# Replication of delta in batches of four PSUM banks, shared banks for the norms and the result, the residual added by VectorE, and a new instruction order in an adaLN + gated-state + mixture-of-experts kernel

## The chip, the cores and the metric

One Trainium2 chip, one core. The metric is the device time of one execution in microseconds (us). The kernel before takes 754.2 us (median of three runs, 753.36 to 754.99).

## The reference

8,192 tokens of 128 features pass two sublayers, each behind a layer norm with a learned scale and shift:

```python
h = layernorm(x) * (1 + ca) + sa
# attention sublayer, per token, with D = 128 features and N = 16 states:
lifted  = tanh(relu(h @ Wl1 + bl1) @ Wl2 + bl2)
x_trans = relu(concat([h, lifted]) @ Wf1 + bf1) @ Wf2 + bf2
Bm, Cm  = x_trans @ W2 + b2, x_trans @ W3 + b3
delta   = softplus(x_trans @ W1 + b1)
dA      = exp(-celu(delta[d] * A[d, n]))
h_new   = dA * state_init[d, n] + x_trans[d] * delta[d] * Bm[n]
out[d]  = sum_n Cm[n] * h_new[d, n]
x = x + ga * out
h = layernorm(x) * (1 + cb) + sb
# second sublayer: each token goes to the best of 8 experts (128 -> 512 -> 128, gelu)
x = x + gb * gate * expert(h)
```

The sum over n splits in two: a *first term* with dA (16 x 128 exponentials of exponentials per token) and a *second term*, x_trans * delta * sum_n(Bm*Cm).

## The kernel before, in words

The program has two stages. The **chunk stage** handles 16 chunks of 512 tokens: first sublayer, second norm, routing, and a scatter of each token's row to the region of its expert in DRAM. The **tile stage** then runs 72 tiles of 128 rows through the experts. The change touches the chunk stage, and of the tile stage one name of a PSUM bank (`y_banks`).

A chunk's steps are small closures, one engine instruction or a few each, that wait on semaphores and signal one when done. The order of an engine's instructions is set by a table of slots (`TENSOR_SLOTS`, `SCALAR_SLOTS`, `VECTOR_SLOTS`, `POOL_SLOTS`, lines 91 to 112): a chunk owns 16 slots, a step at slot 20 of chunk n is issued in the *turn* of chunk n+1, one at slot -28 in the turn of chunk n-2. `pipeline` sorts what falls into a turn by slot and issues it. So a turn of an engine mixes chunks n-2 to n+3, and a waiting instruction holds up all that is sorted behind it on its engine. I write step[+2] for the step of chunk n+2 in the turn of chunk n.

The steps by their chain, with the lines of the kernel before: `normed` (L925) normalises x, `turn` (L659) transposes it into PSUM, `h1` (L514), `z1` (L665), `a1` (L519), `z2` (L669), `tanh_in` (L937), `tanh_1..3` (L525 to L533), `z3` (L679 and L680, two products), `a3` (L540), `z4` (L684), `x_trans` (L546), `z5` (L688), `softplus_in`, `softplus_1`, `softplus_2`, `softplus_out` (L942, L556, L560, L951) give delta; `zc` (L692) and `c_rep` (L552) give C. For the first term `reps` (L714) copies 8 features of delta to 16 state rows each by a selection product, 16 groups of 128 rows per chunk, each a 32-row product of a quadrant; ScalarE's `exp_1` (L568) and VectorE's `arg` (L980) read each group's bank, `exp_2` (L575) takes two groups at a time, GpSimd's `weighed` (L1203) multiplies them by C, and `summed` (L722, four steps of four products) adds up the states. The second term is `zb` (L698), `cb` (L964), `s` (L703), `dx` (L957), `second_term` (L973). `first_term` (L987) joins both, `turn_o` (L731, L732) transposes the result back while an identity product adds x in the same bank, `x1` (L581) copies it out, the second norm follows (`norm2`, ScalarE's `ln_var2` and `rstd2`, `normed2` L1024, `turn_h2` L741, `h2` L598, `back_h2` L747, `rows_h2` L1030), then `logits` (L754 to L759), the choice of an expert, `ranks` (L765 to L774), `gate_rows` (L1083), `place_1..3`, and GpSimd's `send` (L1214), four indirect DMAs per chunk.

PSUM has eight banks of 128 x 512. Before, three of them (`ps_d`) take the replicated delta in batches of 3, 3, 3, 3, 2 and 2 groups; `ps_2` serves `turn`, `zb` and `s`; `ps_o` the first term; `ps_x` the result and the second norm; `ps_0` and `ps_1` the other products. A batch of `reps` waits until `arg` has read every bank that it overwrites:

```python
BATCHES = ((0, 1, 2), (3, 4, 5), (6, 7, 8), (9, 10, 11), (12, 13), (14, 15))
last = max(g for g in range(-NG, batch[0]) if BANK[g % NG] in [BANK[i] for i in batch])
e.wait_ge(arg_ready, NG * c.n + last + 1)
```

`x1` waits in both kernels for the DMAs of the `send` of two chunks earlier, since it writes the same half of `row`.

Of the kernel before, what the change touches and what calls it, by code (L numbers as in the profile page):

```python
# [94 lines left out]
SCALAR_SLOTS = dict(  # L95
    exp_1=(1.75, 1.86, 1.98, 5.11, 5.12, 5.13, 6.68, 6.69, 6.7, 9.23, 9.24, 9.25, 11.28, 11.29, 14.19, 15.14),
    exp_2=(2.86, 5.28, 5.9, 8.58, 10.79, 11.93, 15.1, 15.55), h1=-29.6, a1=-27.56, tanh_1=-24.07, tanh_2=-23.37,
    tanh_3=-21.19, a3=-20, x_trans=-16.48, softplus_1=-15.38, softplus_2=-14.26, c_rep=-12.27, x1=21.39,
    ln_var2=23.61, rstd2=25.01, h2=28.81, probs=40.01)
# [49 lines left out]
def build(nc, a, out):  # L149
    with ExitStack() as ctx:  # L150
# [77 lines left out]
        dx = sb("dx", [P, CH])  # L228
# [66 lines left out]
        ps_2 = ps("ps_2")  # L295
        ps_d = [ps("ps_d0"), ps("ps_d1"), ps("ps_d2")]
# [194 lines left out]
        def _(e):  # L491
# [17 lines left out]
            def chunk_steps(c):  # L509
                def h1():  # L510
                    e.wait_ge(xn_turned, c.n + 1)
                    e.wait_ge(cols_ready, c.n + 1)
# [49 lines left out]
                def exp_1(i):  # L562
# [14 lines left out]
                def x1():  # L577
                    e.wait_ge(o_turned, c.n + 1)
# [713 lines left out]
```

## Time and profile before

| | us |
|---|---|
| median of three runs | 754.2 (753.36 to 754.99) |
| the profiled execution | 755.04 |
| its span, first to last instruction | 752.6 |
| around the span | 2.44 |
| mean granted TensorE clock | 0.861 of full speed |

The chunk stage takes about the first 590 us, the tile stage the rest. In the page and in the answers of the trace, PE is TensorE (PEld its weight loads), DVE VectorE, ACT ScalarE, POOL GpSimd. The granted clock is 1.00 at 2.4 GHz and 0.50 at 1.2 GHz. A product of float32 shows as two matmul instructions, so "x2" is one step and "x6" a batch of three groups.

### The profile page before, as it was taken

How to read it: one execution, taken by the hardware profiler on the slowest of the kernel's cores; microseconds unless marked ns; L12 is line 12 of the kernel's file. 1: busy time of each engine (PE TensorE's matmuls, PEld its weight loads, DVE VectorE, ACT ScalarE, POOL GpSimd, SP SyncE). 2: the span in 40 equal slices, each digit the busy share in tenths (PEclk: the TensorE clock that was granted, in tenths of full speed). 3: DMA queues.
4: the chain of work that ended last, by engine and by line, in shares of the span. 5: the costliest groups of instructions: out<-in, count | busy, mean ns of one | idle time of the engine just before them, and what ended most of it. 6: DMA issues, size and time to landing. Idle time of an engine off the chain costs nothing.

```text
span 752.6 us, 12891 instructions
## 1 busy us (share of the span) xinstructions
PE 621.4 (83%) x3444; PEld 335.2 (45%) x3444; DVE 514.1 (68%) x1535; ACT 505.1 (67%) x995; POOL 450.7 (60%) x268
## 2 busy tenths in 40 slices
PE   2667789889898898998989988897675499999994
PEld 2321234233442334333333433332224498999993
DVE  3786776686867767577685776866645466876683
ACT  1327778787787878778787787876641366666662
POOL 0004565686776866768776686776873145755573
PEclk9969979898797988979888798896765699999997
DMA  8900000010010100101011010110101535444440
GB/s 271 351 23 1 0 1 0 1 42 30 15 42 0 42 18 24 42 0 42 1 41 42 0 42 0 43 42 1 43 21 64 140 110 144 135 122 125 121 122 6
DMA packets 25309, 43.48 MB, mean 58 GB/s; under 512 B 5676, under 2 KB 17711, under 8 KB 25152
## 3 DMA queue, kind: packets, MB, share of 16 engines
q1 hardware_dynamic: 18880, 26.32, 12.0%
q0 software_dynamic: 6400, 16.82, 6.2%
q8 instruction: 12, 0.20, 0.1%
q14 instruction: 17, 0.14, 0.1%
HBM read 24.74 MB, written 18.91 MB: 58 GB/s over the span
## 4 chain that ended last, share of the span: by engine, by line
PE 64%; ACT 11%; DVE 9%; issue 8%; POOL 3%; DMA 3%; SPq 1%; DVEq 0%; ACTq 0%; POOLq 0%
PE ps_d L714 14%; PE ps L798 8%; PE ps_o L722 5%; PE ps L679 4%; PE ps L703 4%; ACT u L568 3%; DVE u L980 3%; PE ps L680 3%; ACT u L575 3%; PE ps L669 2%; PE ps L665 2%; PE ps L688 2%; DMA rows<-row,slot 2%; PE ps_o L808 2%; PE ps L808 2%
## 5 line engine op out<-in xcount | busy, mean ns | idle before, releaser
L1203 POOL TENSOR_TENSOR u<-u,crep 128x1024 f32<-128x1024 f32 x128 | 302.1, 2365 | 192.8 <-ACT u L575 191.0
L980 DVE SCALAR_TENSOR_TENSOR u<-ps_d,a_pos,u 128x512 f32<-128x512 f32 x256 | 181.1, 746 | 102.4 <-ACT u L568 101.1
L568 ACT ACTIVATE u<-ps_d,a_neg 128x512 f32<-128x512 f32 x256 | 160.1, 686 | 61.5 <-PE ps_d L714 60.3
L714 PE MATMUL ps_d<-delta,consts 32*128 32x512 f32 x512 | 132.7, 751 | 38.7 <-DVE u L980 38.5
L575 ACT ACTIVATE u<-u 128x1024 f32<-128x1024 f32 x128 | 135.4, 1058 | 9.0 <-DVE u L980 8.2
L1223 POOL DMA_INDIRECT out_dram<-u x72 | 84.7, 1176 | 72.9 <-DVE u L1187 46.4
L627 ACT ACTIVATE u<-ps,x_in 128x128 f32<-128x128 f32 x288 | 82.4, 369 | 50.5 <-PE ps L798 48.0
L798 PE MATMUL ps<-u,x_in 128*128 128x128 f32 x576 | 78.2, 280 | 7.8 <-issue 6.5
L714 PEld LDWEIGHTS ps_d<-delta,consts 32*128 32x128 f32 x512 | 34.6, 211 | 107.6 <-DVE u L980 72.1
L1214 POOL DMA_INDIRECT rows<-row,slot x64 | 63.8, 997 | 28.0 <-issue 16.4
L798 PEld LDWEIGHTS ps<-u,x_in 128*128 128x128 f32 x576 | 71.7, 196 | 8.9 <-issue 7.3
L722 PE MATMUL ps_o<-u,hsel 128*32 128x512 f32 x512 | 71.2, 633 | 1.8 <-POOL u L1203 1.8
L1165 DVE COPY x_in<-ffn 128x644 f32 x72 | 35.8, 497 | 12.9 <-DVE u L1177 2.9
L1187 DVE TENSOR_TENSOR u<-u 128x128 f32<-128x128 f32 x72 | 21.1, 292 | 23.0 <-issue 20.7
L703 PE MATMUL ps<-cb,eighth 128*128 128x512 f32 x32 | 31.9, 1098 | 4.6 <-DVE cb L964 4.6
L679 PE MATMUL ps<-h1t,wf 128*128 128x512 f32 x32 | 31.1, 1072 | 0.3 <-issue 0.2
L620 ACT ACTIVATE u<-ps_d 128x128 f32<-128x128 f32 x72 | 21.1, 293 | 15.0 <-PE ps_d L790 15.0
L688 PE MATMUL ps<-xt,w 128*128 128x512 f32 x32 | 18.8, 670 | 14.9 <-ACT xt L546 14.9
L790 PE MATMUL ps_d<-consts,u 128*128 128x128 f32 x72 | 20.2, 280 | 12.8 <-DMA u<-rows 12.8
L1169 DVE COPY x_in<-ffn 128x512 f32 x72 | 30.4, 422 | 0.0
L722 PEld LDWEIGHTS ps_o<-u,hsel 128*32 128x32 f32 x512 | 10.4, 110 | 44.6 <-issue 36.0
L540 ACT ACTIVATE a<-ps,bf_all 128x512 f32<-128x512 f32 x16 | 11.0, 687 | 26.7 <-PE ps L680 20.9
(175 smaller groups left out, 1028.9 us busy)
## 6 DMA issues: line engine op xcount, KB each, us to landing
u<-rows SPq DMA_DIRECT2D x72, 192.5 KB, 2.5
ffn<-ffn_W_dram SPq DMA_DIRECT2D x2, 2048.0 KB, 19.6
x_in<-x_dram SPq DMA_DIRECT2D x1, 3584.0 KB, 13.6
rows<-pad SPq DMA_DIRECT2D x8, 192.5 KB, 5.4
out_dram<-u POOLq DMA_INDIRECT x72, 2.9
rows<-row,slot POOLq DMA_INDIRECT x64, 2.8
consts<-consts_dram SPq DMA_DIRECT2D x1, 760.0 KB, 4.9
x_in<-x_dram SPq DMA_DIRECT2D x2, 256.0 KB, 3.4
```

Of the source, the lines that this page charges most:

```text
L568: e.activation(u[:, k, qd, :], ps_d[BANK[i]][:, :], ACT.Exp, scale=a_neg[:, NK * qd + k:NK * qd + k + 1]).then_inc(e_ready, 1)
L575: e.activation(two, two, ACT.Exp, scale=-1.0, bias=1.0).then_inc(g_ready, 1)
L627: ins = e.activation(hid[:, t.q % 2, f, :], (ps_0, ps_1)[t.q % 2][:, f * P:(f + 1) * P], ACT.Gelu, bias=w1s[:, t.q % 4, F + f:F + f + 1])
L679: e.matmul(ps_1[:, :], wf1[:, 0, :], h1t[:, :], start=True, stop=False)
L703: e.matmul(ps_2[:, :], eighth[:, :], cb[:, :], start=True, stop=True).then_inc(s_ready, 1)
L714: e.matmul(ps_d[BANK[i]][:, :], sel[rows_of, i // NQ, :], delta[rows_of, c.q, :], start=True, stop=True).then_inc(rep_ready, 1)
L722: ins = e.matmul(ps_o[32 * qd:32 * qd + 32, :], hsel[:, NK * qd + k, :], u[:, k, qd, :], start=(k == 0), stop=(k == NK - 1))
L798: ins = e.matmul((ps_0, ps_1)[t.q % 2][:, f * P:(f + 1) * P], w1s[:, t.q % 4, f * P:(f + 1) * P], xst[:, t.q % 2, :], start=True, stop=True)
L980: e.scalar_tensor_tensor(out=u[:, k, qd, :], in0=ps_d[BANK[i]][:, :], scalar=a_pos[:, g:g + 1], in1=u[:, k, qd, :], op0=ALU.mult, op1=ALU. ...
L1203: e.tensor_tensor(u[:, k, q0:q1, :], u[:, k, q0:q1, :], crep[:, c.q, :].unsqueeze(1).broadcast_to([P, q1 - q0, CH]), ALU.mult)\
L1214: e.indirect_dma_start(rows, bass.IndirectOffsetOnAxis(ap=slot[:, c.q, j:j + 1], axis=0), row[:, c.q, j, :], None, bounds_check=last_row, ...
L1223: e.indirect_dma_start(out, bass.IndirectOffsetOnAxis(ap=xs[:, t.q, ROW - 1:ROW].bitcast(U32), axis=0), ys[:, t.q, :], None, bounds_check= ...
```

## The change

1. A fourth bank `ps_d3` takes the place of `ps_2`. `reps` runs in four batches of four groups, one per bank and per quadrant of rows, each after all four `arg` of the batch before.
2. `turn` moves from `ps_2` to `ps_x`: first and second norm share a bank. `turn` waits for `rows_h2` of three chunks earlier (`AHEAD`), `turn_o` for `h1` of three chunks later.
3. `zb` and `s` move from `ps_2` to `ps_o`. `zb` waits for the second norm's `newton_3` of the chunk before, `summed` for `second_term` of its own chunk.
4. `turn_o` only transposes (four instructions for 16); a new VectorE step `residual` adds x in PSUM, and `x1` waits for it.
5. `xt` and `dx` become double buffers.
6. New slots for all steps, and tables of slots for what runs once (statistics of the first norm, modulation). In the sort of a turn `summed` of all four moves to the next turn, `send` from chunk n-2 to chunk n-3, and `send` stands behind `weighed_7` of chunk n-1. The statistics of the first norm, which all stood ahead of the turn of chunk 0, are spread from there to the turn of chunk 2, in five groups for four.

The core of the diff:

```diff
 TENSOR_SLOTS = dict(
-    reps=(-0.31, 3.5, 7.27, 8.44, 11.92, 13.68), summed=(13.82, 15.34, 16.04, 18.43), turn=-31.4, z1=-28.72,
-    z2=-28.27, z3=-19.36, z4=-17.72, z5=-17.41, zb=-8.05, zc=-13.79, s=-6.02, turn_h2=29.52, back_h2=31.05,
-    logits=37.43, ranks=41.1, turn_o=(19.98, 21, 21.01, 21.07))
+    reps=(1.31, 3.18, 8.04, 10.76), summed=(17.44, 17.72, 17.73, 17.74), turn=-34.04, z1=-29.77, z2=-24.33, z3=-21.18,
+    z4=-19.28, z5=-15.09, zb=11.27, zc=-13.45, s=13.45, turn_h2=27.49, back_h2=29.16, logits=39.69, ranks=41.23,
+    turn_o=20.88)
...
+    exp_1=(1.18, 4, 4.01, 4.02, 4.88, 4.89, 6.07, 6.97, 9.6, 9.61, 10.38, 10.39, 11.89, 12.27, 12.58, 14.04),
+    exp_2=(4.29, 5.95, 7.05, 7.06, 11.18, 11.79, 14.45, 15.65), h1=-30.21, a1=-27.77, tanh_1=-23.88, tanh_2=-21.39,
+    tanh_3=-20.81, a3=-19.38, x_trans=-17.38, softplus_1=-15.8, softplus_2=-15.59, c_rep=-11.61, x1=22.55,
+    ln_var2=26.82, rstd2=26.94, h2=29.89, probs=39.1)
...
+    arg=(3.6, 4.91, 5.01, 5.02, 5.41, 5.42, 7.24, 7.25, 8.81, 9.84, 10.29, 10.3, 11.88, 11.89, 15.28, 15.29),
+    norm2=(24.35, 24.36, 26.59, 26.84, 26.85), normed=-34.49, cols_copy=-29.87, tanh_in=-25.52, softplus_in=-15.07,
+    softplus_out=-12.44, dx=-11.59, cb=11.9, second_term=15.49, first_term=21.16, residual=21.23, normed2=27.8,
...
+VECTOR_ONCE = dict(
...
+    -21.97, -17.37, -17.36, -15.89), clamp_gb=(-10.18, -10.17, -10.16, -4.53, 1.07), ln1_stats=(-45.84, -28.46,
+    -14.81, -2.94, -2.93, 3.05, 7.89, 13.85, 19.35, 20.26, 21.17, 21.18, 29.41, 32.68, 37.99, 38.95),
...
 POOL_SLOTS = dict(
-    weighed=(-5.23, -3.5, 0.33, 4.54, 5.05, 5.06, 5.82, 5.83), send=40.05)
+    weighed=(10.04, 12.94, 13.69, 13.7, 13.71, 22.48, 22.49, 24.3), send=57.89)
...
-        ps_2 = ps("ps_2")
-        ps_d = [ps("ps_d0"), ps("ps_d1"), ps("ps_d2")]
+        ps_d = [ps("ps_d0"), ps("ps_d1"), ps("ps_d2"), ps("ps_d3")]
...
                 def x1():
-                    e.wait_ge(o_turned, c.n + 1)
+                    e.wait_ge(x1_here, c.n + 1)
...
                     e.wait_ge(xn_ready, c.n + 1)
-                    if c.has(2):
-                        e.wait_ge(y2_ready, c.n - 1)
+                    if c.has(AHEAD + 1):
+                        e.wait_ge(h2_ready, c.n - AHEAD)
...
-                        ins = e.transpose(ps_2[:, j * P:(j + 1) * P], xn[:, j, :], ident)
+                        ins = e.transpose(ps_x[:, j * P:(j + 1) * P], xn[:, j, :], ident)
...
                 def zb():
-                    if not c.static() or c.n + 1 < NCH:
-                        e.wait_ge(h1_ready, c.n + 2)
-                    e.matmul(ps_2[:, :], w2r[:, :, :].rearrange("p n d -> p (n d)"), xt[:, :],
+                    e.wait_ge(xt_ready, c.n + 1)
+                    e.wait_ge(rstd2_done, c.n)
+                    e.matmul(ps_o[:, :], w2r[:, :, :].rearrange("p n d -> p (n d)"), xt[:, c.q, :],
...
-                def reps(batch):
-                    if batch == BATCHES[0]:
+                def reps(k):
+                    if k == 0:
                         e.wait_ge(delta_ready, c.n + 1)
...
+                    if k or c.has(1):
+                        e.wait_ge(arg_ready, NG * c.n + NQ * k)
+                    else:
+                        e.wait_ge(gb_here, 2)
+                    for qd in range(NQ):
+                        rows_of = slice(32 * qd, 32 * qd + 32)
+                        e.matmul(ps_d[qd][:, :], sel[rows_of, k, :], delta[rows_of, c.q, :],
                                  start=True, stop=True).then_inc(rep_ready, 1)
...
                     if k == 0:
-                        e.wait_ge(rstd2_done, c.n)
+                        e.wait_ge(y2_ready, c.n + 1)
...
-                    e.matmul(ps_x[:, j * P:(j + 1) * P], ident, x_of(c, j), start=True, stop=False)
-                    ins = e.matmul(ps_x[:, j * P:(j + 1) * P], o[:, j * P:(j + 1) * P], ident,
-                                   start=False, stop=True)
...
+                def turn_o():
+                    e.wait_ge(o_ready, c.n + 1)
+                    e.wait_ge(h2_ready, c.n)
+                    e.wait_ge(h1_ready, min(c.n + AHEAD + 1, NCH) if c.static() else c.n + AHEAD + 1)
+                    for j in range(J):
+                        ins = e.transpose(ps_x[:, j * P:(j + 1) * P], o[:, j * P:(j + 1) * P], ident)
+                    ins.then_inc(o_turned, 1)
...
+                def residual():
+                    e.wait_ge(o_turned, c.n + 1)
+                    x = (x_in[:, c.n, :] if c.static() else
+                         x_in[:, bass.ds(c.n, 1), :].rearrange("p o t -> p (o t)"))
+                    e.tensor_tensor(ps_x[:, :], ps_x[:, :], x, ALU.add).then_inc(x1_here, 1)
```

## Rows read from the trace of the kernel before

**Rows 1.** The page, busy us and share of the span, TensorE:

```profile
PE 621.4 (83%) x3444; PEld 335.2 (45%) x3444; DVE 514.1 (68%) x1535; ACT 505.1 (67%) x995; POOL 450.7 (60%) x268
```

**Rows 2.** Busy time by stretch: span, PE, PEld, DVE, ACT, POOL, granted clock, DMA, GB/s:

```profile
250.00:283.00 33.00, 29.76 (x148) 11.64 (x147) 24.46 (x65) 27.16 (x42) 24.20 (x15) 0.90 0.08 31
283.00:316.00 33.00, 29.59 (x141) 12.08 (x140) 22.93 (x63) 25.52 (x40) 23.14 (x13) 0.84 0.07 26
580.00:752.60 172.60, 140.95 (x1239) 139.15 (x1238) 116.53 (x383) 96.18 (x361) 89.07 (x76) 0.93 0.40 112
```

**Rows 3.** The instructions of line 987, `first_term`: ns min/median/max, first and last start:

```profile
L987 DVE SCALAR_TENSOR_TENSOR o<-ps_o,mod_t,y x16: 743/751/752, 94.0 to 561.9; 128x512 f32<-128x512 f32 x16
```

**Rows 4.** Timeline of PE in two turns: start us, us, engine, line, instruction, [idle before]:

```profile
285.24 0.38 PE L731 MATMUL ps_x<-x_in,consts 128*128 x2
...
287.02 0.31 PE L754 MATMUL ps<-br,row 128*128 128x32 f32 x2
...
288.15 1.13 PE L714 MATMUL ps_d<-delta,consts 32*128 32x512 f32 x6
289.22 1.12 PE L698 MATMUL ps<-xt,w2r 128*128 128x512 f32 x2
292.15 1.13 PE L714 MATMUL ps_d<-delta,consts 32*128 32x512 f32 x6 [1.81 <-DVE u L980]
294.06 0.62 PE L765 MATMUL ps<-base,row 128*128 128x32 f32 x2 [0.77 <-DVE oh L1066]
...
294.90 2.05 PE L703 MATMUL ps<-cb,eighth 128*128 128x512 f32 x2
...
298.89 2.08 PE L679 MATMUL ps<-h1t,wf 128*128 128x512 f32 x2
...
304.93 1.07 PE L722 MATMUL ps_o<-u,hsel 128*32 128x512 f32 x8
...
335.18 0.60 PE L741 MATMUL ps_x<-consts,xn 128*128 128x128 f32 x4
```

**Rows 5.** Busy time by stretch, PE alone, a slow stretch of the fill (PE, clock):

```profile
69.00:72.30 3.30, 3.30 (x8) 0.51 0.01 2
```

**Rows 6.** Busy time by stretch, all engines, a slow stretch (columns as in rows 2):

```profile
294.20:304.20 10.00, 10.00 (x32) 4.25 (x34) 6.75 (x20) 6.07 (x9) 5.92 (x3) 0.50 0.00 0
304.20:324.80 20.60, 18.03 (x101) 7.30 (x97) 14.29 (x34) 17.20 (x28) 15.74 (x9) 1.00 0.10 38
```

**Rows 7.** Timeline of ACT, four neighbours without idle time (columns as in rows 4):

```profile
291.87 1.06 ACT L575 ACTIVATE u<-u 128x1024 f32<-128x1024 f32 x1
292.81 0.63 ACT L529 ACTIVATE th<-th 128x512 f32<-128x512 f32 x1
293.33 0.18 ACT L591 ACTIVATE ps_o<-lnv 128x4 f32<-128x4 f32 x1
293.43 1.84 ACT L568 ACTIVATE u<-ps_d,a_neg 128x512 f32<-128x512 f32 x3
```

**Rows 8.** Timeline of DVE, three `arg` in a row:

```profile
290.03 2.07 DVE L980 SCALAR_TENSOR_TENSOR u<-ps_d,a_pos,u 128x512 f32<-128x512 f32 x3
```

**Rows 9.** Groups by line and shape: an add of PSUM and SBUF:

```profile
L1177 DVE TENSOR_TENSOR u<-ps_x,x_in 128x128 f32<-128x128 f32 x18 | 5.1, 284 | 0.6 <-PE ps_x L808 0.6
```

**Rows 10.** Timeline of POOL, one `send` (four DMAs) and the next `weighed`:

```profile
311.71 1.02 POOL L1214 DMA_INDIRECT rows<-row,slot  x1
...
316.59 2.38 POOL L1203 TENSOR_TENSOR u<-u,crep 128x1024 f32<-128x1024 f32 x1
```

**Rows 11.** Timelines: the last DMA of a `send` (POOL), and `x1`, which waited for it:

```profile
535.36 0.98 POOL L1214 DMA_INDIRECT rows<-row,slot  x1 [0.30 <-issue]
...
539.47 0.60 ACT L581 ACTIVATE row<-ps_x 128x512 f32<-128x512 f32 x1 [1.99 <-DMA rows<-row,slot]
```

**Rows 12.** The fill: DVE's statistics of the first norm, and PE's wait for `cb`:

```profile
37.04 0.86 DVE L882 BATCH_NORM_STATS2 stats<-x_in 128x6 f32<-128x128 f32 x4
...
49.30 2.08 PE L703 MATMUL ps<-cb,eighth 128*128 128x512 f32 x2 [4.57 <-DVE cb L964]
```

**Rows 13.** The instructions of line 925, `normed`: ns min/median/max:

```profile
L925 DVE TENSOR_SCALAR xn<-x_in,moments x64: 331/342/2445, 6.2 to 460.9; 128x128 f32 x40, 128x128 f32<-128x128 f32 x24
```

More of the change, by code:

```diff
@@ L95 @@
+    turn_o=20.88)
 SCALAR_SLOTS = dict(
[L96 to L99, printed above, removed]
+    exp_1=(1.18, 4, 4.01, 4.02, 4.88, 4.89, 6.07, 6.97, 9.6, 9.61, 10.38, 10.39, 11.89, 12.27, 12.58, 14.04),
@@ new lines @@
+    softplus_out=-12.44, dx=-11.59, cb=11.9, second_term=15.49, first_term=21.16, residual=21.23, normed2=27.8,
+    rows_h2=30.23, largest=39.4, compare=39.89, score=40.19, best=40.47, choice=41.07, denominator=40.56, gate=42.08,
+    gate_rows=42.48, tokens=33.15, place_1=43.42, place_2=42.65, place_3=44.01)
+TENSOR_ONCE = dict(
+    columns=-33.61, gate_rows=(-31.44, -27.22))
+SCALAR_ONCE = dict(
+    silu=-34.59, ln1_log=(-36.69, -22.49, -9.42, 4.21, 42.97), ln1_exp=(-35.79, -22.25, -8.15, 5.21, 45.89))
@@ L611, in chunk_steps @@
                     x1=x1, ln_var2=ln_var2, rstd2=rstd2, h2=h2, probs=probs)
-            ln1 = [(at + 0.5 * i, lambda g=g, step=step: step(g)) for g, at in enumerate((-36, -22, -15.5, -3.5))
-                   for i, step in enumerate((ln1_log, ln1_exp))]
-            pipeline(e, chunk_steps, once=[(-32.5, silu_exp)] + ln1, **CHUNKS)
+            once = placed(
+                SCALAR_ONCE, silu=silu_exp, ln1_log=[lambda g=g: ln1_log(g) for g in range(len(LN1))],
+                ln1_exp=[lambda g=g: ln1_exp(g) for g in range(len(LN1))])
+            pipeline(e, chunk_steps, once=once, **CHUNKS)
             def turned(t):
@@ L646, in gate_rows @@
                 for b in range(B // 2):
-                    ins = e.matmul((ps_o, ps_x)[half][:, b * D:(b + 1) * D], sc_rep[:, half * B // 2 + b, :],
+                    ins = e.matmul(ps_d[1 + half][:, b * D:(b + 1) * D], sc_rep[:, half * B // 2 + b, :],
                                    wmod[:, 5, :], start=True, stop=True)
@@ L702, in s @@
                     e.wait_ge(cb_ready, c.n + 1)
-                    e.matmul(ps_2[:, :], eighth[:, :], cb[:, :], start=True, stop=True).then_inc(s_ready, 1)
-                def reps(batch):
-                    if batch == BATCHES[0]:
+                    e.matmul(ps_o[:, :], eighth[:, :], cb[:, :], start=True, stop=True).then_inc(s_ready, 1)
+                def reps(k):
+                    if k == 0:
                         e.wait_ge(delta_ready, c.n + 1)
-                    last = max(g for g in range(-NG, batch[0]) if BANK[g % NG] in [BANK[i] for i in batch])
-                    if last >= 0 or c.has(1):
-                        e.wait_ge(arg_ready, NG * c.n + last + 1)
-                    for i in batch:
-                        rows_of = slice(32 * (i % NQ), 32 * (i % NQ) + 32)
-                        e.matmul(ps_d[BANK[i]][:, :], sel[rows_of, i // NQ, :], delta[rows_of, c.q, :],
+                    if k or c.has(1):
[5 more added lines that the diff above has]
+                        e.matmul(ps_d[qd][:, :], sel[rows_of, k, :], delta[rows_of, c.q, :],
                                  start=True, stop=True).then_inc(rep_ready, 1)
@@ L777, in chunk_steps @@
                     TENSOR_SLOTS,
-                    reps=[lambda b=b: reps(b) for b in BATCHES], summed=[lambda k=k: summed(k) for k in range(NK)],
+                    reps=[lambda k=k: reps(k) for k in range(NK)], summed=[lambda k=k: summed(k) for k in range(NK)],
                     turn=turn, z1=z1, z2=z2, z3=z3, z4=z4, z5=z5, zb=zb, zc=zc, s=s, turn_h2=turn_h2, back_h2=back_h2, logits=logits,
-                    ranks=ranks, turn_o=[lambda j=j: turn_o(j) for j in range(J)])
-            pipeline(e, chunk_steps, once=[(-32, columns)]
-                     + [(-26.3 + 0.5 * h, lambda h=h: gate_rows(h)) for h in range(2)], **CHUNKS)
+                    ranks=ranks, turn_o=turn_o)
+            pipeline(e, chunk_steps, once=placed(TENSOR_ONCE, columns=columns,
+                                                 gate_rows=[lambda h=h: gate_rows(h) for h in range(2)]), **CHUNKS)
             def tile_steps(t):
@@ L1118, in chunk_steps @@
                     softplus_out=softplus_out, dx=dx_, cb=cb_, second_term=second_term,
-                    first_term=first_term, normed2=normed2, rows_h2=rows_h2, largest=largest,
+                    first_term=first_term, residual=residual, normed2=normed2, rows_h2=rows_h2, largest=largest,
                     compare=compare, score=score_, best=best, choice=choice, denominator=denominator, gate=gate_,
```

92 lines of the change are left out of this document (44 added, 48 removed).

## The prediction

> **What bounds the kernel now.** I read the page's busy shares first: TensorE leads with 83% [rows 1]. Busy time by stretch says where: in the chunk stage PE works 29.6 to 29.8 of 33 us, no other engine over 27.2, and the clock is 0.84 to 0.90 [rows 2]. The tile stage and the last scatters, from 580 us on [rows 2], are left alone but for the name of a bank, so they cost the same. The sixteen `first_term` give the period of a chunk: (561.9 - 94.0) / 15 = 31.19 us [rows 3]. The timeline of PE shows what a period is made of [rows 4]: step after step without a gap, then one stretch where PE waits for `arg` (1.81 us) and the choice of an expert (0.77), and behind it the clock at half: `s` takes 2.05 where `zb` took 1.12. The slow stretch lasts 10.0 us, of which PE works all 10.0, and PE loses half of that; then the clock is full for 20.6 us [rows 6]. A turn with 0.90 has some 6.6 us at half clock, one with 0.84 some 10.5 (33 x 2 x 0.10 or 0.16) [rows 2]. So a turn is about 25 us of PE work at full clock, 3 to 5 us lost to the clock, 2 to 3 us of waits.
>
> **The change, part by part.**
>
> *Prices.* At full clock PE passes to the next step after 1.07 us for a 512-column product or a batch of `reps`, 0.99 for `summed`, 1.13 for `logits`, 0.84 for `ranks`, 0.53 for four transposes, 1.78 for the old `turn_o` (287.02 - 285.24) [rows 4]. ACT passes on after 0.94 for an `exp_2`, 0.52 to 0.58 for another of 512 columns, 0.12 for a tiny one; the last result of a run comes at 0.69 [rows 7]. `arg` takes 0.75, in a row 0.66 each [rows 8].
>
> *Replication.* Six batches become four; four groups on four row quadrants should take the time that three take, since the three already overlap (x6 in 1.13) [rows 4]. Saved: 2 x 1.07 = 2.1 us of PE a chunk. That four don't overlap is bounded by 4/3 of 1.07, +0.36 a batch; I take none.
>
> *`turn_o`.* 1.78 becomes 0.53: 1.25 us less PE. *`residual`* is new on VectorE. An operation on all 512 columns takes 0.75 [rows 3], four adds of 128 columns 4 x 0.284 = 1.14 [rows 9]; I take 0.75, as it is one instruction of 512. Behind it on DVE stand `arg_4`, `arg_5` and `tanh_in`, behind its result `x1`. The walk below leaves over 1 us at each, so it costs nothing up to 1.14.
>
> *A turn, walked by the new order.* Zero is the end of `summed_3[-1]`; all is at full clock first.
> PE: `z1`, `zc`, `reps_1`, `z2` (4 x 1.07), `turn_o` 0.53, `logits` 1.13: to 5.94. ACT starts `a1` when `z1` lands, 1.13, and then runs `exp_2`, `c_rep`, two `exp_1`, `exp_2`, `exp_1`, `x1`, `exp_1`: 0.58 + 0.94 + 0.56 + 1.16 + 0.94 + 0.58 + 0.5 + 0.69 = 5.95, to 7.1. `arg_7` ends at 7.85; only then may `reps_2` start, done at 9.0. ACT meanwhile runs two `exp_2`, `probs`, `tanh_1`, to 9.54, then `exp_1_8`, to 10.2. DVE runs four `arg` (2.73) and two small steps (0.2, an estimate), to 13.2. `reps_3` starts at 13.25. PE stood still for 13.25 - 5.94 - 1.1 - 0.84 (`ranks`) = 5.4 us: twice what it waits now. Here ACT and DVE bound the turn, not PE.
> From 13.25 on PE has work without a gap: `reps_3`, two of `z3`, `zb`, `z4`, `s`, `z5`, `reps_0` (8 x 1.07), `turn_h2`, `back_h2`, `turn` (3 x 0.53), four `summed` (4 x 0.99): 14.1 us, plus 0.25 for `z3`, which waits for `place_1`. Period at full clock: 13.25 + 14.1 + 0.25 = 27.6.
>
> *The added waits.* `summed_0` waits for `second_term`, with `z1` to `logits` behind it: in the walk `second_term` lands at 22.6, `summed_0` comes at 23.6. `zb` waits for `newton_3`, done at 14.4, and comes at 16.7. `turn` waits for `rows_h2` at 20.6 and comes at 20.9. `summed_3` waits for the last `weighed` (2.37 behind the last `exp_2`), done near 25.5; it comes at 26.6. None is late, but three come within 1.1 us. The double buffers remove waits that stand on no path here.
>
> *The clock.* In the rows the clock fell 1.8 to 3.9 us after PE went idle (the later one: idle from 290.34, slow from 294.2) [rows 4, 6], and came back 6.6 to 10.5 us later [rows 2]. Laid on the walk: idle from 5.94, slow from 7.7 to 9.8, full again between 14.3 and 20.3. Of PE's gapless run from 13.25, 1 to 7 us are slow; I take the middle, 4, as the earlier part of the slow stretch now lies in the idle time. It costs half, 2.0, less the 0.25 for `place_1` that it covers, plus 0.25 for a `reps_2` that is slow in some turns. Period 29.6.
>
> *Fill and drain.* Before chunk 0, DVE computes all statistics, some 1.2 us a chunk, and PE waits 4.57 us for a `cb` held up behind them [rows 12]. Most of them move into turns where DVE has time. But `silu` now precedes `normed[0]`, so chunk 0 starts a few us later, and the thinner fill runs at half clock. Between -7 and +3; I take -2, the middle. `send` leaves one turn later; each of its four DMAs takes 1.2 us of POOL (316.59 - 311.71 = 4.88) [rows 10]. After the last `weighed` both orders have three `send` left and the turns there are nearly empty: 0.
>
> *Sum*, against the profiled execution, 755.0: 15 x (31.19 - 29.6) = -23.9, fill -2, so 729.1. The median stands 0.8 lower: **728 us**.
>
> *A rule against the change.* By the Trainium skill (Perfetto Trace Analysis, Matmuls) independent matmul groups should rotate through banks, so that the next group is written while one is evacuated; four groups on four banks leave none free. The walk agrees: `reps_2` and `reps_3` wait 2.0 and 1.4 us for `arg`. By the rule alone those 3.4 us would eat the 3.35 saved (2.1 + 1.25), and the sum would be no change; the walk counts them, and gains because the slow stretch falls into that idle time.
>
> **The rivals.**
> *A, the clock stays low, slower.* The place is PE's gapless run. If more than about 7.2 us of it are at half clock, 27.6 + 3.6 = 31.2 and the gain is gone. For it: PE's idle time doubles. Against it: in the fill the clock came back after 3.3 us of PE work [rows 5]. If all 10.5 us fall there, the period is 32.8, 24 us more than now, less the 2 of the fill: 776; halfway 764. The Trainium skill (TensorE: Matmul & The Clock Gate, HAM oscillation) describes such kernels, whose every burst starts throttled after a wait; this trace agrees with one slow stretch a turn.
> *B, a new wait on ScalarE.* `x1` now waits for a `send` of the same turn. The last of the four DMAs starts 3.9 us into it and landed 4.1 us after its start [rows 10, 11]: 8.0 after the last `weighed`, which is near -2 in the walk, so at 6.0, and `x1` comes at 5.9. Likewise `gate_rows` may meet a `weighed` on GpSimd: one `normed` took 2.4 us instead of 0.34 [rows 13]. Either costs 1 us a turn: 743.
> *C, the clock recovers early*, as in the fill: 1 us slow, period 28.3, so 709.
> *D, nothing.* The PE time saved becomes idle time at a handover that I have too short: 754.
>
> **How the numbers follow.** Forecast 0.50, A 0.16, B 0.13, C 0.15, D 0.06. The forecast's own bounds are 1.5 to 5.8 us slow (28.6 to 30.5: 714 to 742). The range takes in B, most of C and the near half of A: 708 to 764. A measurement of this kernel tells 0.2% from no change. Faster: forecast, B and C, 0.78; same D, 0.06; slower A, 0.16.
>
> **What would show it.** Right: a batch of `reps` as x8 in about 1.1 us; `first_term` 29 to 30.5 us apart; PE idle for about 5 us a turn ahead of `reps_2` and `reps_3`; slow stretches that begin in that idle time; the share of ACT and DVE up. Wrong: slow stretches over 7 us from `reps_3` on; `x1` idle behind the DMA; `summed_3` waiting for GpSimd; a `reps` batch of 1.4 us; `residual` over 1.2 us; the first `first_term` beyond 98 us (94.0 now [rows 3]).

## The result, and the profile after

The kernel after takes **729.5 us** (median of 4 runs, 726.4 to 732.6) against 754.6 us before; the ratio is 0.966, with a 95% interval of 0.9625 to 0.9699. The forecast was 728.0, in a range of 708 to 764, with 0.78 on faster.

The page of the kernel after: busy time by engine, the granted clock in 40 slices, and the costliest group of instructions.

```profile
PE 546.3 (75%) x3252; PEld 309.9 (42%) x3252; DVE 523.8 (72%) x1555; ACT 500.7 (69%) x997; POOL 447.8 (61%) x268
...
PEclk9766797797887978978879779786665799999997
...
L728 PE MATMUL ps_d<-delta,consts 32*128 32x512 f32 x512 | 99.0, 852 | 71.1 <-DVE u L991 71.1
```

TensorE is 75 us less busy than before [rows 1], and waits 71 us ahead of `reps`. In the two stretches of [rows 2] it now works 26 of 33 us, less than ScalarE. The third line below is one slow stretch, which answers to [rows 6].

Busy time by stretch in the kernel after (columns as in rows 2):

```profile
250.00:283.00 33.00, 26.11 (x146) 11.73 (x142) 26.24 (x68) 29.41 (x47) 26.97 (x15) 0.84 0.09 34
283.00:316.00 33.00, 25.89 (x133) 10.52 (x133) 25.38 (x78) 28.07 (x45) 26.29 (x15) 0.79 0.06 24
312.50:323.00 10.50, 7.14 (x35) 2.97 (x36) 9.04 (x37) 9.87 (x17) 8.78 (x5) 0.51 0.00 0
```

Three lines' instructions in the kernel after (`first_term`, `residual`, `x1`): ns min/median/max, first and last start, and what `x1` waited for:

```profile
L998 DVE SCALAR_TENSOR_TENSOR o<-ps_o,mod_t,y x16: 739/741/751, 101.0 to 542.7; 128x512 f32<-128x512 f32 x16
...
L1005 DVE TENSOR_TENSOR ps_x<-ps_x,x_in x16: 681/699/700, 103.3 to 544.2; 128x512 f32<-128x512 f32 x16
...
L592 ACT ACTIVATE row<-ps_x x16: 598/620/623, 105.2 to 546.8; 128x512 f32<-128x512 f32 x16
...
  DMA rows<-row,slot: 9.6, 1
```

These give the account of the two profiled executions. From the first `first_term` to the last: 467.9 us before [rows 3], 441.7 after, so 26.2 less, and a mean period of 441.7 / 15 = 29.45 against 31.19. The first one comes 7.0 us later (101.0 against 94.0), and what follows the last is 2.6 us shorter. Together -21.8, which is the change of the span, 752.6 to 730.8. The execution profiled after, 732.6 us, is the slowest of its four, 3.1 above their median; how much of the 7.0 belongs to it alone is taken up with fill_early below.

One turn of TensorE in the kernel after (columns as in rows 4):

```profile
305.14 1.12 PE L679 MATMUL ps<-h1t,wl 128*128 128x512 f32 x2
...
308.13 0.66 PE L745 MATMUL ps_x<-consts,o 128*128 128x128 f32 x4
...
310.51 0.17 PE L770 MATMUL ps<-priority,ones_bf 128*128 128x8 bf16 x1
313.10 2.09 PE L728 MATMUL ps_d<-delta,consts 32*128 32x512 f32 x8 [2.42 <-DVE u L991]
316.91 0.64 PE L776 MATMUL ps<-base,row 128*128 128x32 f32 x2 [1.72 <-DVE oh L1083]
...
318.94 2.09 PE L728 MATMUL ps_d<-delta,consts 32*128 32x512 f32 x8 [1.04 <-DVE u L991]
320.97 2.00 PE L693 MATMUL ps<-h1t,wf 128*128 128x512 f32 x2
322.80 1.02 PE L694 MATMUL ps<-th,wf_neg 128*128 128x512 f32 x2
323.66 1.02 PE L712 MATMUL ps_o<-xt,w2r 128*128 128x512 f32 x2
...
329.15 1.14 PE L728 MATMUL ps_d<-delta,consts 32*128 32x512 f32 x8
330.22 3.64 PE L736 MATMUL ps_o<-u,hsel 128*32 128x512 f32 x32
333.79 1.12 PE L679 MATMUL ps<-h1t,wl 128*128 128x512 f32 x2
```

Read it from one `z1` to the next. Up to `logits` TensorE hardly stops; then it waits 2.42, 1.72 and 1.04 us for VectorE (`reps_2`, `ranks`, `reps_3`); the clock is at its lower level, 1.2 GHz, from 312.5 to 323.0, so `reps_2`, `reps_3` and `z3` take 2.0 to 2.1 us for what takes 1.14 at 329.15. From 318.94 on there is no gap.

### The profile page after: what moved, and what is told of

Read it like the earlier page. It is cut to its first block, busy times and chain, and to the rows that moved or that the text cites. A ratio compares the mean times of both kernels' runs of the same rounds, so it can differ in the third digit from the quotient of the medians.

```text
span 730.8 us, 12506 instructions
## 1 busy us (share of the span) xinstructions
PE 546.3 (75%) x3252; PEld 309.9 (42%) x3252; DVE 523.8 (72%) x1555; ACT 500.7 (69%) x997; POOL 447.8 (61%) x268
## 4 chain that ended last, share of the span: by engine, by line
PE 54%; DVE 17%; ACT 13%; issue 10%; DMA 2%; POOL 2%; SPq 1%; DVEq 1%; ACTq 0%; POOLq 0%
PE ps_d L728 9%; PE ps L809 8%; DVE u L991 8%; PE ps_o L736 5%; ACT u L579 5%; PE ps L693 4%; PE ps_d L819 3%; PE ps L694 3%; PE ps_o L712 3%; PE ps L679 2%; ACT u L586 2%; PE ps L698 2%; PE ps_o L819 2%; PE ps_x L819 2%; PE ps L702 2%
## 5 line engine op out<-in xcount | busy, mean ns | idle before, releaser
L579 ACT ACTIVATE u<-ps_d,a_neg 128x512 f32<-128x512 f32 x256 | 161.9, 691 | 14.5 <-PE ps_d L728 11.2
L728 PE MATMUL ps_d<-delta,consts 32*128 32x512 f32 x512 | 99.0, 852 | 71.1 <-DVE u L991 71.1
L728 PEld LDWEIGHTS ps_d<-delta,consts 32*128 32x128 f32 x512 | 25.8, 237 | 105.0 <-DVE u L991 96.0
L736 PE MATMUL ps_o<-u,hsel 128*32 128x512 f32 x512 | 60.4, 613 | 1.1 <-POOL u L1220 1.1
L819 PE MATMUL ps_d<-x_in,u 128*128 128x128 f32 x288 | 38.1, 275 | 0.3 <-ACT u L639 0.3
L819 PEld LDWEIGHTS ps_d<-x_in,u 128*128 128x128 f32 x288 | 35.0, 192 | 0.5 <-ACT u L639 0.5
L736 PEld LDWEIGHTS ps_o<-u,hsel 128*32 128x32 f32 x512 | 15.5, 112 | 45.1 <-issue 27.9
L776 PE MATMUL ps<-base,row 128*128 128x32 f32 x32 | 10.2, 410 | 31.3 <-DVE oh L1083 31.3
L975 DVE SCALAR_TENSOR_TENSOR cb<-ps_o,smalls,crep 128x512 f32<-128x512 f32 x16 | 12.0, 749 | 28.7 <-PE ps_o L712 28.7
## 6 DMA issues: line engine op xcount, KB each, us to landing
ffn<-ffn_W_dram SPq DMA_DIRECT2D x2, 2048.0 KB, 20.3
```

The source lines that it names most:

```text
L579: e.activation(u[:, k, qd, :], ps_d[i % NQ][:, :], ACT.Exp, scale=a_neg[:, NK * qd + k:NK * qd + k + 1]).then_inc(e_ready, 1)
L728: e.matmul(ps_d[qd][:, :], sel[rows_of, k, :], delta[rows_of, c.q, :], start=True, stop=True).then_inc(rep_ready, 1)
L736: ins = e.matmul(ps_o[32 * qd:32 * qd + 32, :], hsel[:, NK * qd + k, :], u[:, k, qd, :], start=(k == 0), stop=(k == NK - 1))
L819: ins = e.matmul(y_banks[t.q % 4][:, 0:D], hid[:, t.q % 2, f, :], w2s[:, t.q % 4, f, :], start=(f == 0), stop=(f == FC - 1))
```

## The experiments

The question is what made the 25 us: the batches and their order, the saved `turn_o`, or the clock. "Steady turn" is the distance from one `z1` to the next in the middle of the chunk stage, read from the timeline of TensorE; where turns alternate, both lengths stand. The mean period, from `first_term` as above, also holds the uneven first and last turns. Each ratio is against executions of the kernel before that were timed with that run (medians 752.7 to 754.6 us).

| kernel | us | ratio (95%) | steady turn, us | mean period |
|---|---|---|---|---|
| before | 754.6 | 1 | 31.0 to 32.7 | 31.19 |
| after | 729.5 | 0.966 (0.963, 0.970) | 28.65 / 29.37 | 29.45 |
| warm_after | 699.7 | 0.930 (0.927, 0.934) | 26.52 | 27.31 |
| x_by_pe | 725.6 | 0.964 (0.960, 0.967) | 27.80 / 28.28 / 29.25 | 28.95 |
| two_by_two | 731.3 | 0.971 (0.969, 0.974) | 28.44 / 29.58 | 29.49 |
| three_banks | 875.3 | 1.160 (1.156, 1.165) | 37.3 to 41.3 | 38.36 |
| warm_before | 747.3 | 0.988 (0.982, 0.994) | 30.1 to 33.0 | 30.67 |
| x_by_dve_before | 751.1 | 0.997 (0.994, 0.999) | 30.8 to 32.6 | 31.06 |
| warm_before_late | 708.7 | 0.941 (0.937, 0.945) | 28.55 | 28.21 |
| late_before | 760.7 | 1.008 (1.006, 1.010) | 31.7 / 33.1 | 31.42 |
| warm_late_x_by_dve | 739.9 | 0.981 (0.978, 0.984) | 28.30 / 33.09 | 30.20 |
| warm_x_by_pe | 706.9 | 0.938 (0.934, 0.942) | 26.90 | 27.93 |
| fill_early | 729.8 | 0.969 (0.964, 0.973) | 28.64 / 29.37 | 29.51 |
| warm_fill | 696.8 | 0.924 (0.921, 0.928) | 26.51 | 27.52 |

### warm_after: the clock held up

In the places where TensorE waits in a turn, it computes products that nobody reads, into banks that are free there.

```diff
-    turn_o=20.88)
+    turn_o=20.88, warm=(7.9, 9.0, 10.0))
...
+                def warm(bank, count, width):
...
+                    for _ in range(count):
+                        e.matmul(bank[:, 0:width], ident, consts[:, 0:width], start=True, stop=True)
...
+                    warm=[lambda g=g: warm(*g) for g in ((ps_o, 2, 512), (ps_0, 2, 512), (ps_0, 1, 512))])
```

> The changed kernel, with products that nobody reads put where TensorE waits (two before reps_2 into ps_o, two behind it and one behind ranks into ps_0, each about 1.0 us), to keep its clock up. Theory (about a third of each turn at half clock, 4 to 6.5 us of it inside the gapless run of TensorE, which costs half of that): the slow stretches go, the period falls from 29.45 to 27 to 27.7 us and the time to 700 to 710 us. Rival (the turn is set by the handovers between ScalarE and VectorE, and the slow stretch lies beside them): 725 to 735 us.

Measured: 699.7 us. Busy time by stretch in warm_after, the last of three alike, and then its timeline of TensorE, one turn:

```profile
283.00:316.00 33.00, 31.64 (x178) 13.14 (x170) 28.09 (x71) 30.69 (x49) 28.26 (x17) 1.00 0.13 48
```

```profile
284.31 1.13 PE L679 MATMUL ps<-h1t,wl 128*128 128x512 f32 x2
...
289.70 1.96 PE L758 MATMUL ps_o<-consts 128*128 128x512 f32 x4
292.27 1.14 PE L728 MATMUL ps_d<-delta,consts 32*128 32x512 f32 x8 [0.60 <-DVE u L1004]
293.34 1.98 PE L758 MATMUL ps<-consts 128*128 128x512 f32 x4
...
297.51 1.14 PE L728 MATMUL ps_d<-delta,consts 32*128 32x512 f32 x8 [0.33 <-DVE u L1004]
...
310.83 1.13 PE L679 MATMUL ps<-h1t,wl 128*128 128x512 f32 x2
```

The granted clock is 1.00 through the stretch, where it was 0.79, and every steady turn lasts 26.52 us. So the clock costs the kernel after some 2.5 us of a steady turn (29.0, the mean of 28.65 and 29.37, less 26.5), and 30 us in all. Adding work to TensorE was the gain.

### x_by_pe: `turn_o` as before, in the new order

```diff
-                        ins = e.transpose(ps_x[:, j * P:(j + 1) * P], o[:, j * P:(j + 1) * P], ident)
+                        e.matmul(ps_x[:, j * P:(j + 1) * P], ident, x_of(c, j), start=True, stop=False)
+                        ins = e.matmul(ps_x[:, j * P:(j + 1) * P], o[:, j * P:(j + 1) * P], ident,
+                                       start=False, stop=True)
```

`residual` goes, and `x1` waits for `o_turned`.

> The changed kernel in its new order, but x is added by identity products in PSUM again, as before, and the VectorE step residual is gone. TensorE has 1.25 us more work in each turn, VectorE 0.7 less. Theory (these products stand ahead of the wait for arg_7 and only shorten TensorE's idle time): within 4 us of the changed kernel, 725 to 734 us, and where the idle time gets shorter the clock may fall later. Rival (each us of TensorE counts wherever it stands, as the sum of prices has it): 15 x 1.25 = 19 us more, about 748 us.

Measured: 725.6 us; the intervals of this kernel and of the kernel after overlap, so the 1.25 us of TensorE that the change saves in `turn_o` buys nothing measurable. TensorE stands still behind it anyway, and its mean clock is a little higher with the work (0.846 against 0.826). The steady turn is even 0.6 us shorter than in the kernel after (means of 28.44 and 29.01), so at this clock the new `turn_o` with `residual` may lose a little.

### two_by_two: batches that wait for two banks at a time

```diff
-                    if k or c.has(1):
-                        e.wait_ge(arg_ready, NG * c.n + NQ * k)
...
+                        if (k or c.has(1)) and qd % 2 == 0:
+                            e.wait_ge(arg_ready, NG * c.n + NQ * k - 2 + qd)
```

> The changed kernel, with each batch of four replications waiting for its banks in pairs: two start when two arg are done, the other two when all four are. Theory (the wait of reps_2 and reps_3 is not what ScalarE waits for, it has other work until then): 725 to 738 us, nothing gained, a little lost where a batch no longer runs as one. Rival (the four banks without a spare one cost the 3.4 us of waits a turn that stand before reps_2 and reps_3): 1 to 1.3 us a batch earlier, 680 to 715 us.

Measured: 731.3 us, period 29.49 against 29.45: nothing. Timeline of TensorE in two_by_two, in one turn (its `z1` starts at 301.79):

```profile
313.87 3.19 PE L728 MATMUL ps_d<-delta,consts 32*128 32x512 f32 x8
317.00 2.08 PE L693 MATMUL ps<-h1t,wf 128*128 128x512 f32 x2
318.86 1.91 PE L694 MATMUL ps<-th,wf_neg 128*128 128x512 f32 x2
320.57 1.68 PE L712 MATMUL ps_o<-xt,w2r 128*128 128x512 f32 x2
322.09 0.60 PE L752 MATMUL ps_x<-consts,xn 128*128 128x128 f32 x4
```

`reps_3` does start earlier, 12.1 us behind `z1` instead of 13.8, but takes 3.19 us, and the lower clock now lasts until 20.3 us behind `z1` instead of 17.9 (323.0 - 305.14). So the earlier start was followed by more gapless work at half clock, and the turn came out the same (means of 29.01 in both). What pairs are worth at full clock was not tried.

### three_banks: six batches on three banks in the new order

The batches and banks of the kernel before, with `reps=(1.31, 3.18, 7.95, 9.0, 10.76, 10.83)`; all other steps stand where the change puts them.

> The changed kernel with three replication banks and batches of 3, 3, 3, 3, 2 and 2 as before, the other banks and the order as in the change. Theory (a batch of four takes the time of a batch of three, and each batch is a handover TensorE to ScalarE to VectorE and back): one more batch in the gapless run, 1.07 us, and one more handover in the part that ScalarE and VectorE bound, 1 to 2 us: 2 to 3 us a turn, 755 to 775 us. Rival (the gain comes from the new order and the fill, not from the batches): 725 to 740 us.

Measured: 875.3 us, far off both. Waits of ScalarE in three_banks, grouped: us in total, times, longest:

```profile
ACT u L581 <- PE ps_d L731: 195.7, 66, 6.1
```

Before, the same wait came to 60.3 us in 71 times; after, it is not among the first six of ScalarE's waits. In the new order every `exp_1` stands where a batch of four delivers it, and a batch of three makes it wait for a batch that TensorE reaches only later. So this tells nothing of what three banks cost by themselves: batches and order are one change and can't be undone apart by this edit. The other half, batches of four in the old order, was not tried.

### warm_before, late_before and warm_before_late: the old order with its clock held up

First the same unread products in the kernel before (768 columns ahead of the fourth batch, 256 behind it).

> The kernel before, with unread products where TensorE waits behind zb (three of 256 columns, 1.6 us) and behind the batch after it (one, 0.5 us), into ps_0. Theory (TensorE bounds the whole turn there, and the slow stretch of 6.6 to 10.5 us costs half of itself): the clock stays up, the period falls by 3.3 to 4.5 us, to 27 to 28, and the time to 690 to 710 us. Rival (the slow stretch lies beside the work of others): 745 to 757 us.

Measured: 747.3 us, as the rival has it. Timelines of VectorE and of TensorE in warm_before:

```profile
302.19 3.16 DVE L938 TENSOR_SCALAR xn<-x_in,moments 128x128 f32 x4
...
308.31 2.08 PE L688 MATMUL ps<-xt,w 128*128 128x512 f32 x2 [2.80 <-ACT xt L546]
```

The clock no longer fell where it had, but `normed`, 1.11 us before, took 3.16, while GpSimd ran a `weighed` (302.33 to 304.76). `arg` stood behind it, then `exp_2` and `x_trans`; TensorE waited 2.80 us for `x_trans`, and the clock fell there (2.08 for a pair that takes 1.13). So `normed` was moved behind `second_term` in the same kernel, and, to see that move alone, also without the unread products:

```diff
-    norm2=(22.81, 22.82, 25.38, 26.27, 28.21), normed=-34.87, cols_copy=-30.19, tanh_in=-26.33, softplus_in=-16.77,
+    norm2=(22.81, 22.82, 25.38, 26.27, 28.21), normed=-31.5, cols_copy=-30.19, tanh_in=-26.33, softplus_in=-16.77,
```

> Edit: the kernel before with the unread products, and normed moved from between two arg to after second_term, so that it no longer meets weighed on GpSimd (there one normed of 3.16 us instead of 1.11 stood ahead of arg). Theory (the old order gave the clock's gain back because normed then met weighed): period 28.7 to 29.8 instead of 30.67, 715 to 735 us. Rival (the old order has no place for the gain; ScalarE and VectorE take it as another wait): period 30.2 to 30.9, 740 to 752 us.

> Edit: the kernel before with normed moved behind second_term, and no unread products. Theory (the 45 us between the old order and the old order with both edits are the clock's; the move alone leaves the clock falling once a turn, in the old place): period 30.7 to 31.3, 744 to 757 us. Rival (the place of normed is what the old order loses by, and the unread products added little): period 28.3 to 29.5, 710 to 728 us.

Measured: 708.7 us with both edits and 760.7 with the move alone: 6.3 us below the lower end that the first theory gave, and 3.7 above the upper end of the second. Busy time by stretch in warm_before_late, its `z1` at both ends of one turn, and the `z1` at both ends of seven turns of the kernel before:

```profile
206.00:316.00 110.00, 103.79 (x558) 45.49 (x558) 89.01 (x236) 97.38 (x152) 87.96 (x46) 1.00 0.07 25
```

```profile
291.57 1.13 PE L665 MATMUL ps<-h1t,wl 128*128 128x512 f32 x2
...
320.12 1.12 PE L665 MATMUL ps<-h1t,wl 128*128 128x512 f32 x2
```

```profile
251.13 1.12 PE L665 MATMUL ps<-h1t,wl 128*128 128x512 f32 x2
...
473.28 1.13 PE L665 MATMUL ps<-h1t,wl 128*128 128x512 f32 x2
```

The old order at a clock of 1.00 has a steady turn of 28.55 us, nearly all of them alike. With that the gain of the change can be split. At full clock a turn goes from 28.55 to 26.52: 2.0 us by batches and order (and `turn_o`, next). As the kernels stand it goes from 31.7 (mean of seven turns) to 29.0: 2.7 us. The other 0.7 would be clock, which costs the old order 3.2 us a turn and the new one 2.5. This split is an estimate, since warm_before_late also moves `normed`: against the turn of late_before (mean 32.4), which has that move, the clock costs the old order 3.8.

By the Trainium skill (SBUF — State Buffer, SBUF: two separate sides) VectorE, in some of its instructions, and GpSimd share a port pair, which one holds for a whole instruction while the other is blocked. The 3.16 us of `normed` beside a `weighed` agree with it; that `normed` is such an instruction no run here shows by itself. With the move `normed` still took 1.94 us in the turn at 315 us, and 1.9 to 2.1 in late_before. Whether the shorter meeting or the new place is what helped was not taken apart.

### x_by_dve_before and warm_late_x_by_dve: the new `turn_o` in the old order

`turn_o` as four transposes and `residual` at slot 21.5, first in the kernel before, then in warm_before_late.

```diff
-                    e.matmul(ps_x[:, j * P:(j + 1) * P], ident, x_of(c, j), start=True, stop=False)
...
+                    ins = e.transpose(ps_x[:, j * P:(j + 1) * P], o[:, j * P:(j + 1) * P], ident)
...
+                    e.tensor_tensor(ps_x[:, :], ps_x[:, :], x, ALU.add).then_inc(x1_here, 1)
```

> The kernel before with one part of the change: turn_o only transposes and VectorE adds x in PSUM, in the old order. Theory (in the old order TensorE bounds the turn from end to end but for 2 to 3 us of waits, so 1.25 us less of it counts there): 735 to 748 us. Rival (the new VectorE step delays arg and x1 by as much as TensorE gains, and the idle time brings the clock down earlier): 752 to 765 us.

> Edit: the old order with the unread products and normed behind second_term (708.7 us), and x added by VectorE in PSUM, so that turn_o is four transposes. Theory (in that order TensorE works with hardly a gap at full clock, 104 us of 110, so TensorE time saved is time saved): 1.25 us less a turn, period 26.9 to 27.5, 689 to 698 us. Rival (ScalarE, busy 97 of 110 us, or the handover through x1 binds as closely): period 27.9 to 28.4, 704 to 712 us.

Measured: 751.1 us, a ratio of 0.997 (0.994 to 0.999), between the two expectations; and 739.9 us, worse than both. Timeline of TensorE in warm_late_x_by_dve, two neighbouring turns:

```profile
282.18 1.46 PE L746 MATMUL ps<-consts 128*128 128x256 f32 x6
285.10 1.13 PE L715 MATMUL ps_d<-delta,consts 32*128 32x512 f32 x6 [1.46 <-DVE u L992]
...
291.96 2.08 PE L680 MATMUL ps<-h1t,wf 128*128 128x512 f32 x2
...
318.09 1.13 PE L715 MATMUL ps_d<-delta,consts 32*128 32x512 f32 x6 [1.38 <-DVE u L992]
...
322.71 1.12 PE L680 MATMUL ps<-h1t,wf 128*128 128x512 f32 x2
```

Where the clock stays up, a turn lasts 28.30 us, 0.25 less than without the edit: of 1.25 us saved on TensorE, most goes into a longer wait for `arg` (1.38 us; a turn of warm_before_late shows 0.52 there). Behind it the clock falls in every second turn, which then lasts 33.1; why not in the others, whose wait is nearly as long (1.38 against 1.46), is not shown. The unread products were left as they were, so the longer wait was not filled. So even in the old order `arg` on VectorE binds closely behind TensorE, and my expectation of a TensorE-bound turn was wrong.

### warm_x_by_pe: the old `turn_o` at full clock

> Edit: the changed kernel with the unread products, and x added by TensorE's identity products again, without residual. Theory (the 1.25 us of TensorE that the residual saves lies in the half of a turn that ScalarE and VectorE bound, so it is worth nothing with the clock up either, and a busier TensorE helps the clock): 695 to 701 us, period 27.1 to 27.4. Rival (with the clock up TensorE is the bound through the whole turn, and the 1.25 us come back): period 28.3 to 28.6, 715 to 720 us.

Measured: 706.9 us, between theory and rival. The steady turn is 26.90, only 0.38 us above warm_after; but one early turn lasts 35.4. Timelines of VectorE and TensorE in that turn:

```profile
136.74 5.07 DVE L1115 TENSOR_SCALAR row<-mod_r,gate 128x128 f32<-128x128 f32 x4
...
142.48 2.05 PE L693 MATMUL ps<-h1t,wf 128*128 128x512 f32 x2 [4.46 <-DVE base L1130]
```

`gate_rows`, else 0.86 us, took 5.07 while GpSimd ran two `weighed` (136.96 to 141.73); `z3` waited 4.46 us, and then ran at the lower clock (granted 0.50 from 142.48 to 147.73; 2.05 us for what takes 1.10 in warm_after). The same turn of warm_after lasts 28.7; with that in its place the time would be about 706.9 - 6.7 = 700, inside what the theory gave (an estimate). The products that nobody reads were left as they are, so part of the 0.38 may be theirs.

### fill_early and warm_fill: the small operations of turn 0

In the kernel after, some statistics and a clamp stand between `softplus_in` and `dx` of turn 0; they were moved ahead of `softplus_in`, first alone, then with the unread products.

```diff
-    -21.97, -17.37, -17.36, -15.89), clamp_gb=(-10.18, -10.17, -10.16, -4.53, 1.07), ln1_stats=(-45.84, -28.46,
-    -14.81, -2.94, -2.93, 3.05, 7.89, 13.85, 19.35, 20.26, 21.17, 21.18, 29.41, 32.68, 37.99, 38.95),
...
+    -21.97, -17.37, -17.36, -15.89), clamp_gb=(-10.18, -10.17, -10.16, -4.53, 0.5), ln1_stats=(-45.84, -28.46,
+    -14.81, -2.94, -2.93, 0.6, 7.89, 13.85, 19.35, 20.26, 21.17, 21.18, 29.41, 32.68, 37.99, 38.95),
...
```

> Edit: the changed kernel, but the last clamp of the gate rows, the statistics of chunks 3 to 5 and their logarithm are moved ahead of softplus_in of turn 0, into a place where VectorE waits 6.6 us for PE; in the changed kernel they stand between softplus_in and dx, where PE waits 4.20 us for dx, and ScalarE 1.32 us for the variance. Theory (the first first_term came 7.0 us later because these small operations stand in the middle of turn 0): the first first_term comes 3 to 6 us earlier, at 95 to 98 us, the period stays at 29.3 to 29.6, and the time falls to 724 to 727 us. Rival (turn 0 is long by the order of the turn itself, which the later turns overlap and the first can't): the first first_term stays at 100 to 102, the time at 728 to 731.

> Edit: the same move of the small operations of turn 0, in the changed kernel with the unread products that hold TensorE's clock up. If the fill and the clock are separate costs, as the first theory says, the time is 3 to 6 us under the 699.7 us of the unread products alone: 694 to 697. If the fill is long for another reason: 699 to 702.

Measured: 729.8 and 696.8 us. The first `first_term` of fill_early came at 94.4 us, earlier than either expectation. But x_by_pe and two_by_two, which have the fill of the kernel after up to the first batch, show that the 101.0 of the kernel after is a late one. Their `first_term`:

```profile
L1000 DVE SCALAR_TENSOR_TENSOR o<-ps_o,mod_t,y x16: 740/741/751, 97.6 to 531.8; 128x512 f32<-128x512 f32 x16
L998 DVE SCALAR_TENSOR_TENSOR o<-ps_o,mod_t,y x16: 741/743/752, 96.3 to 538.6; 128x512 f32<-128x512 f32 x16
```

| | first batch | first `first_term` | between |
|---|---|---|---|
| before | 58.6 | 94.0 | 35.4 |
| after | 60.23 | 101.0 | 40.8 |
| x_by_pe | 56.59 | 97.6 | 41.0 |
| two_by_two | 56.28 | 96.3 | 40.0 |
| fill_early | 53.60 | 94.4 | 40.8 |

So with the new fill the first batch comes earlier or later than before, by the execution; what holds in all is some 5 us more from there to `first_term`. In fill_early the first batch came earlier than in any of them, nothing behind it got shorter, and the median didn't fall. The interval of warm_fill touches that of warm_after, so there too no gain is shown. That the first turn is long by the new order itself fits this, but no run took it apart. warm_fill and warm_after are the fastest kernels here, some 30 us under the kernel after.

## Why the prediction was right

**The walk held where VectorE and ScalarE bind.** Offsets from the start of `z1`, in us; the walk at full clock, the turn at 305 us of the kernel after, and the turn at 284 us of warm_after:

| | walk | after | warm_after |
|---|---|---|---|
| end of `logits` | 5.94 | 5.54 | 5.54 |
| start of `reps_2` | 7.9 | 7.96 | 7.96 |
| start of `reps_3` | 13.25 | 13.80 | 13.20 |
| next `z1` | 27.6 | 28.65 | 26.52 |

In the first half of the turn, in which TensorE waits, the starts of `reps_2` and `reps_3` were right to 0.1 us at full clock, and `logits` ends 0.4 earlier. **The gapless run was priced too long**: 13.3 us (26.52 - 13.20) instead of 14.35. Four `summed` in a row take 3.57 us (330.22 to 333.79), not 4 x 0.99, and some steps pass on after 0.86 rather than 1.07 (322.80 to 323.66). **The clock was priced too cheap**, 2.0 us less 0.25 for what it covers and plus 0.25 for a slow `reps_2`, against some 2.5 (2.1 in the turn shown, 2.9 in its neighbours). The slow stretch did begin in the idle time, as the walk had it, 7.4 us into the turn, with 4.1 us of it behind the start of `reps_3` in the turn shown (318.94 to 323.0), where 4 had been taken; `reps_3` itself comes 0.6 later than at full clock. The two errors partly cancel: the steady turn is 29.0, and the uneven first and last turns raise the mean to 29.45. So the forecast of 29.6 looks better than its terms were, and that is luck.

**Where the gain comes from was wrong.** The prediction has the 3.35 us saved on TensorE eaten by the waits, and a gain because the slow stretch falls into the idle time. By the steady turns at full clock (28.55 and 26.52) some 2.0 of the 2.7 us a turn are there without the clock; 0.7 is the clock's, or 1.3 of 3.4 if late_before is taken as the old order. The prediction worked out no turn at full clock for the old order beyond 25 us of work and 2 to 3 of waits, 27 to 28, and so saw nothing to gain there against its 27.6.

**Replication.** A batch of four takes 1.14 us at full clock, as three did: the zero for the overlap was right. **`residual`** takes 0.70, priced 0.75. That it costs nothing is not shown: the turn without it is 0.6 us shorter in x_by_pe and 0.4 longer at full clock (warm_x_by_pe). **`turn_o`** was priced as 1.25 us less TensorE; the work did fall by that much, but in the half of the turn where the walk itself showed TensorE waiting. The walk, which counts `turn_o` in that half, took nothing from it; the paragraph on the rule, which sets 1.25 us beside the 2.1 of the batches as saved, did. The runs show no gain in x_by_pe, 0.13 a turn in x_by_dve_before (31.19 - 31.06), at most 0.4 in the two at full clock.

**Fill and drain** were a wrong term: forecast -2 and 0, measured +7.0 and -2.6 in the profiled executions. x_by_pe and two_by_two, with the same fill, come to +3.6 and +2.3, so half of the 7.0 or more shows in one execution only, and the other half lies about the upper bound of 3 that the prediction gave. What the term did price, how late chunk 0 starts, came out between 2 us earlier (those two) and 1.6 later (the kernel after). The step that failed is the way through turn 0, which it put at nothing: from the first batch to the first `first_term` it grew by some 5 us in all three. One of the signs named for a wrong prediction, a first `first_term` beyond 98 us, showed in the profiled execution, and not in those two. The sum was saved by the period: 15 x (31.19 - 29.45) = 26.1, forecast 23.9. For the profiled execution the forecast was 729.1 and 732.6 was measured; that the medians lie closer, 728 and 729.5, is chance too.

**The rivals.** A (the clock stays low) has the right mechanism but not the size: with 2.5 us it stays below the 3.6 that would have eaten the gain. The Trainium skill (TensorE: Matmul & The Clock Gate, HAM oscillation) tells of kernels whose bursts start throttled, each after a wait. Both kernels here agree, with a slow stretch a turn, and warm_after puts 30 us on it. B came, in the kernel after, in the drain alone: `x1` waited for its DMA once, 9.6 us (before, three times, 13.4 us in all), and `gate_rows` met a `weighed` in two late turns. One of them, on VectorE, GpSimd and TensorE:

```profile
492.48 5.07 DVE L1100 TENSOR_SCALAR row<-mod_r,gate 128x128 f32<-128x128 f32 x4
...
492.82 4.65 POOL L1220 TENSOR_TENSOR u<-u,crep 128x1024 f32<-128x1024 f32 x2 [0.85 <-ACT u L586]
...
498.15 2.04 PE L712 MATMUL ps_o<-xt,w2r 128*128 128x512 f32 x2 [3.45 <-DVE rstd_t L1034]
```

These two turns, from `first_term` to `first_term`, lasted 30.9 and 31.0 us, where the last two of the kernel before took 29.5 and 28.5; no run takes the meeting out. C (an early recovery) would have needed some 1 us slow. The Trainium skill (Perfetto Trace Analysis, Matmuls) has independent matmul groups rotate through banks, so that one is evacuated while the next is computed. Taken alone the prediction made of that no change, and for two_by_two a gain was its rival; neither came, the second at least not at the clock that two_by_two gets.

## What to carry to other kernels

Price an edit by the half of the turn it stands in: TensorE time saved ahead of a wait was worth little in either order (at most 0.4 us of 1.25), and in one kernel the longer gap came with a lower clock (739.9 us against 708.7). Where a turn has one wait that lets the clock fall, products that nobody reads, put into that wait, may be worth more than the change under study (here 30 us against 25). When such a fill moves VectorE's work, look at which of its operations now meets GpSimd's: moving one that did brought 39 us with the clock held up (747.3 against 708.7), and lost 6.5 without.

## What had not been expected

The clock's price depends on the order as a whole: the old order with the products gained 5 to 7 us, and 45 with `normed` moved as well, though the move alone lost 6.5. The prediction had seen one `normed` stretched beside GpSimd; the size is new: `gate_rows` 0.86 to 5.07 us, sixfold, and `normed` 1.11 to 3.16, in the steady turns of warm_before one after the other. Four `summed` batches back to back pass at 0.89 us each (3.57 / 4) where 0.99 had been read.
